# Three transformer layers on one core: pairs of tiles pipelined through all layers

**Profile.** The page is one execution under the profiler, slowest core; times in us unless marked ns, Lnnn a source line. Parts: engine busy times, 40 slices in busy tenths (PEclk is TensorE's granted clock), DMA queues, the critical chain, the costliest instruction groups (busy, mean ns, idle before and its releaser), DMA issues.

```text
span 509.3 us, 8382 instructions
## 1 busy us (share of the span) xinstructions
PE 384.4 (75%) x3153; PEld 259.8 (51%) x3153; DVE 308.9 (61%) x1124; ACT 117.4 (23%) x201; POOL 170.2 (33%) x175
## 2 busy tenths in 40 slices
PE   2988848537699757979785378896799767987797
PEld 2655537436588633348543145464449433455336
DVE  5494675773677664577858977998311354565411
ACT  1021100001023311200026433321231204763130
POOL 4279485908464626001237000001103014052103
PEclk9989777766799966985597555555799867999899
DMA  8970550104101110000520000000000000000001
GB/s 195 239 171 0 98 103 11 13 0 89 24 9 14 14 14 0 1 0 1 135 58 0 0 1 2 1 2 0 2 0 1 1 1 0 1 3 2 0 1 46
DMA packets 30472, 15.98 MB, mean 31 GB/s; under 512 B 22232, under 2 KB 29152, under 8 KB 30352
## 3 DMA queue, kind: packets, MB, share of 16 engines
q1 hardware_dynamic: 29644, 14.01, 13.5%
q10 hardware_dynamic: 788, 1.44, 1.2%
HBM read 13.62 MB, written 1.81 MB: 30 GB/s over the span
## 4 chain that ended last, share of the span: by engine, by line
PE 53%; DVE 30%; issue 6%; DMA 4%; ACT 4%; SPq 2%; POOL 1%; POOLq 0%; DVEq 0%; ACTq 0%
PE ps L293 10%; PE ps L294 9%; PE ps L530 7%; PE ps L387 6%; PE ps L676 5%; PE ps L306 4%; PE ps L442 3%; PE ps L558 2%; DVE fcol L742 2%; DVE xmT L882 2%; DVE RD L760 2%; DMA o_scratch<-xn 2%; PE ps L545 2%; DMA vexp<-ada_w_dram 2%; DVE rowmax L970 2%
## 5 line engine op out<-in xcount | busy, mean ns | idle before, releaser
L1292 POOL TENSOR_TENSOR x<-x,delta 128x144 f32<-128x144 f32 x48 | 23.5, 489 | 178.9 <-DVE delta L1015 92.0
L1337 POOL TENSOR_TENSOR hT<-qkv 128x2304 f32<-128x2304 f32 x8 | 44.1, 5513 | 4.9 <-ACT qkv L1170 4.9
L293 PE MATMUL ps<-xmT,w 128*128 128x512 f32 (+1 forms) x60 | 35.4, 675 | 9.7 <-DVE xmT L882 9.7
L530 PE MATMUL ps<-hT,ident 128*128 128x256 f32 x144 | 42.0, 458 | 0.0
L676 PE MATMUL ps<-w,hT 128*128 128x144 f32 (+1 forms) x240 | 39.8, 332 | 0.0
L1371 POOL COPY vexp<-qkv 32x144 f32<-32x144 f32 x64 | 24.0, 374 | 43.5 <-ACT qkv L1170 39.8
L970 DVE TENSOR_REDUCE rowmax<-ps 128x16 f32<-128x512 f32 (+1 forms) x24 | 14.4, 601 | 39.1 <-PE ps L530 24.1
L676 PEld LDWEIGHTS ps<-w,hT 128*128 128x128 f32 (+1 forms) x240 | 36.8, 225 | 2.3 <-issue 1.6
L530 PEld LDWEIGHTS ps<-hT,ident 128*128 128x128 f32 x144 | 33.7, 240 | 6.4
L306 PE MATMUL ps<-M,ident 64*64 64x64 f32 (+31 forms) x128 | 18.9, 276 | 23.9 <-DVE M L745 23.6
L306 PEld LDWEIGHTS ps<-M,ident 64*64 64x64 f32 x128 | 14.8, 197 | 38.8 <-DVE M L745 35.6
(11 more groups left out here) (165 smaller groups left out, 796.7 us busy)
## 6 DMA issues: line engine op xcount, KB each, us to landing
gates<-g_scratch SPq DMA_DIRECT2D x12, 288.0 KB, 5.7
kexp<-rot_w_dram SPq DMA_DIRECT2D x1, 2560.0 KB, 24.5
vexp<-ada_w_dram SPq DMA_DIRECT2D x3, 540.0 KB, 12.8
w<-fc_w_dram SPq DMA_DIRECT2D x2, 432.0 KB, 5.7
w<-fc_w_dram SPq DMA_DIRECT2D x2, 360.0 KB, 8.1
wq<-qkv_w_dram SPq DMA_DIRECT2D x2, 324.0 KB, 5.2
x<-x_in_dram SPq DMA_DIRECT2D x2, 288.0 KB, 7.6
o_scratch<-xn SPq DMA_DIRECT2D x32, 18.0 KB
```

What stands on the lines that cost most here:

```text
L293: pe.matmul(dst, lhs(0, k0), rhs(0, k0), start=True, stop=False)
L530: mm = pe.matmul(ps[:, t % 2, 0:HEADS * HEADS], ident[:, :], prod_slot[t % 2][:, d * HEADS * HEADS:(d + 1) * HEADS * HEADS], start=d == 0, ...
L1337: g.tensor_tensor(prod_slot[t % 2].rearrange("p (d h k) -> p d h k", d=DH, h=HEADS), q_.unsqueeze(3).to_broadcast([P, DH, HEADS, HEADS]), ...
```

**Old kernel.**

- median of 3 runs: 510.8 us (507.62 to 512.49)
- profiled execution, its time and its span: 511.11 us, 509.3 us
- busy in the span: TensorE, its weight load, VectorE: 384.4, 259.8, 308.9 us
- busy in the span: ScalarE, GpSimd: 117.4, 170.2 us
- mean granted TensorE clock: 0.786
- chain that ended last, by engine: TensorE 53%, VectorE 30%, issue 6%, DMA 4%, ScalarE 4%

**Reference program.**

```python
# a layer (shift, scale and gate come from silu(cond) @ ada_w + ada_b)
x = x + gate_msa * attention(layernorm(x) * (1 + scale_msa) + shift_msa)
x = x + gate_mlp * (gelu(mod(layernorm(x)) @ fc1_w + fc1_b) @ fc2_w + fc2_b)   # 144 -> 576 -> 144
# layer 0: per token, over heads
attn = softmax(einsum('nthd,ntkd->nthk', q * scale, k)); out = einsum('nthk,ntkd->nthd', attn, v)
# rotation ahead of layer 2
U, _ = qr(P)                       # P is 144 x 64
R = expm(skew(silu(cond) @ W.T + b))    # one 64 x 64 matrix for each sequence
z = x @ U;  x = x + (z @ R - z) @ U.T
```

**Modification.** The phases are replaced by one sequence of 24 attention steps (three layers of eight tiles). Work outside attention goes by pairs of tiles, and tables say in which step a pair's MLP normalisation (XC_AT), fc1, fc2 and next QKV stand. PSUM banks are dealt anew: scores use bank 0, transposed probabilities to projection bank 3, the exponential banks 1 and 2. The application of layer normalisation moves from VectorE to ScalarE, the scaling of layer 0's head outputs from GpSimd to VectorE. fc1 takes 256 columns at a time where it took 512. The other engines' programs are reordered in the same way.

```diff
-ROW2 = P
-CH_STATS, CH_APPLY = 1, 1
-CH_L0 = [(1, 1, 1), (1, 1, 1), (1, 1, 1), (1, 1, 1), (1, 1, 1), (1, 1, 1), (1, 1, 1), (1, 1, 1),
-         (1, 0, 1), (1, 0, 1), (1, 0, 1)]
-CH_L1 = 2
-EXPM = 5 + SQUARINGS
-EXPM_AT = [(), (), (), (), (0, 1), (2, 3), (4, 5), (6, 7), (8,), (9,), ()]
-def share(steps, i, places):
-    return steps * (i + 1) // places - steps * i // places
+ROW2 = R + 2
+KN = NB * HT
+TILES = NB * T
+STEPS = TILES + 4
+CH_START = 3
+CH_AT = [(1, 1, 1)] * 8 + [(2, 2, 1), (1, 2, 2), (2, 3, 2), (2, 3, 2), (2, 3, 2), (2, 3, 2), (2, 3, 2)]
+PIVOTS_AT = next(s for s in range(len(CH_AT)) if CH_START + sum(map(sum, CH_AT[:s + 1])) >= PAIR_STEPS)
+SQUARE_SETS = 2 * SQUARINGS - 1
+EXPM_SETS = 5 + SQUARE_SETS
+EXPM_AT = [(), (), (), (0, 1), (2, 3, 4), (5, 6, 7), (8, 9, 10), (11, 12, 13)]
...
+def lagged(pairs, in_first, later):
+    at = [None] * STEPS
+    for k in pairs:
+        at[2 * k + (in_first if k < HT else later)] = k
+    return at
+XC_AT = lagged(range(KN), 4, 3)
+FC1_AT = lagged(range(KN), 5, 4)
+FC2_AT = lagged(range(KN), 6, 5)
+QKV_AT = lagged(range(1, KN), -2, -1)
...
+        N_SUM = HEADS * HEADS
+        EX = (1, 2)
+        def fc1_banks(k):
+            return (6, 4) if k < 2 else (6, 1)
+        def xc_bank(k):
+            return 6 if k < 2 else 2
+        def fc2_bank(k):
+            return 6 if k < 1 else 2
         cf = [1.0 / factorial(i) for i in range(9)]
-        EX0, EX1 = (3, 4), (5, 6)
         K_ACT = 3
...
+            def pair_products(lhs, rhs):
                 for first in range(2):
                     for i in range(8):
                         for p in range(2):
                             m = (first ^ p) * 8 + i
                             row = slice(R * p, R * p + R)
-                            mm = pe.matmul(ps[row, banks[m // 8], (m % 8) * R:(m % 8 + 1) * R],
+                            mm = pe.matmul(ps[row, EX[m // 8], (m % 8) * R:(m % 8 + 1) * R],
                                            lhs(row, m), rhs(row, m), start=True, stop=True)
-                        if (first, i) != (1, 7):
...
+            def sum_products(t):
+                pe.wait_ge(qk_prod, t + 1)
+                if t >= 1:
+                    pe.wait_ge(sub_done, t)
+                    pe.wait_ge(weights_set, t)
+                if t >= 2:
+                    pe.wait_ge(heads_out, t - 1)
+                src = qk_home(t)
+                for d in range(DH):
+                    mm = pe.matmul(ps[:, 0, 0:N_SUM], ident[:, :], src[:, d * N_SUM:(d + 1) * N_SUM],
+                                   start=d == 0, stop=d == DH - 1)
+                mm.then_inc(s_ps, 1)
...
+            def scores(s):
+                k = s // 2
+                pe.wait_ge(q_sb, k - HT + 1)
+                pe.wait_ge(k_act, k - HT + 1)
+                pe.wait_ge(k_dve, k - HT + 1)
+                pe.wait_ge(sub_done, s)
+                if s == T:
+                    pe.wait_ge(heads_out, T - 2)
+                for c in range(2):
+                    for b in range(B):
...
+            def probs_transpose(s):
+                pe.wait_ge(exp_done, s + 1)
+                pe.wait_ge(gated1, s)
+                for g in range(4):
+                    mm = pe.transpose(ps[:, 3, g * P:(g + 1) * P], probs[:, s % 2, g * P:(g + 1) * P], ident[:, :])
+                mm.then_inc(pT_ps, 1)
...
+            def fc1(k, first, stop):
+                n = k // HT
+                pe.wait_ge(mod_c, k + 1)
+                if k < 2:
+                    pe.wait_ge(qkv_sb, T)
+                else:
+                    pe.wait_ge(ex_fin, 1)
+                for m in range(first, stop):
+                    if m >= 2:
+                        pe.wait_ge(gelu_done, MC * k + m - 1)
+                    elif k >= 1:
+                        pe.wait_ge(gelu_done, MC * k)
+                    rows = min(P, MLP - P * m)
+                    chunked(ps[0:rows, fc1_banks(k)[m % 2], 0:PT_],
+                            lambda kc, k_: w1[0:k_, n % 2, kc, m * P:m * P + rows],
+                            lambda kc, k_: xmT[0:k_, kc, pair_cols(k)]).then_inc(h_ps, 1)
...
+            for s in range(T):
+                k = s // 2
+                a_ch, b_ch, c_ch = CH_AT[s]
+                if s % 2 == 0 and k + 1 < HT:
+                    project_qkv(k + 1)
+                if FC2_AT[s] is not None:
+                    fc2(FC2_AT[s], (0,))
+                chain(a_ch)
+                if FC1_AT[s] is not None:
+                    fc1(FC1_AT[s], 0, MC)
+                if FC2_AT[s] is not None:
+                    fc2(FC2_AT[s], (1,))
+                sum_products(s)
+                chain(b_ch)
+                if s == 0:
+                    rotation_generators()
+                if 1 <= s < NB:
+                    modulation(s)
+                if XC_AT[s] is not None:
+                    transpose_c(XC_AT[s])
+                expm_here = EXPM_AT[s]
+                for e in expm_here[0:1]:
+                    expm(e)
+                if s >= 2:
+                    o_transpose(s - 2)
+                for e in expm_here[1:2]:
+                    expm(e)
+                if s >= 2:
+                    project(s - 2)
+                if s % 2 == 1 and k + 2 < HT:
+                    transpose_a(k + 2)
+                if s == T - 1:
+                    transpose_a(HT)
+                for e in expm_here[2:]:
+                    expm(e)
+                chain(c_ch)
+                if s == T - 1:
+                    project_qkv(HT)
+            for s in range(T, TILES):
+                k = s // 2
+                a_ch, b_ch, c_ch = CH_AT[s] if s < len(CH_AT) else (0, 0, 0)
+                first = s < T + 2
+                if s % 2 == 0:
+                    if FC1_AT[s] is not None:
+                        fc1(FC1_AT[s], 0, 2)
+                    chain(a_ch)
+                    if s > T:
+                        probs_transpose(s - 1)
+                    if FC2_AT[s] is not None:
+                        fc2(FC2_AT[s], (0,))
+                    if first:
+                        o_transpose(s - 2)
+                    if s > T:
+                        values(s - 1)
+                    qk_transpose(k)
+                    if FC2_AT[s] is not None:
+                        fc2(FC2_AT[s], (1,))
+                    chain(b_ch)
+                    if FC1_AT[s] is not None:
+                        fc1(FC1_AT[s], 2, MC)
+                    if k + 1 >= 2 * HT and k + 1 < KN:
+                        rot_transpose(k + 1)
+                    if first:
+                        project(s - 2)
+                    if s > T:
+                        o_transpose(s - 1)
+                    if k + 1 >= 2 * HT and k + 1 < KN:
+                        rot_project(k + 1)
+                    if s > T:
+                        project(s - 1)
+                    if k + 1 >= 2 * HT and k + 1 < KN:
+                        rot_turn(k + 1)
+                    chain(c_ch)
+                    scores(s)
+                    if k + 1 >= 2 * HT and k + 1 < KN:
+                        rot_back(k + 1)
+                    if XC_AT[s] is not None:
+                        transpose_c(XC_AT[s])
+                else:
+                    if first:
+                        o_transpose(s - 2)
+                    if FC2_AT[s] is not None:
+                        fc2(FC2_AT[s], (0,))
+                    chain(a_ch)
+                    if first:
+                        project(s - 2)
+                        transpose_a(k + 1)
+                        fc1(FC1_AT[s], 0, 2)
+                    probs_transpose(s - 1)
+                    if FC2_AT[s] is not None:
+                        fc2(FC2_AT[s], (1,))
+                    if k + 1 < KN and not first:
+                        transpose_a(k + 1)
+                    if FC1_AT[s] is not None and not first:
+                        fc1(FC1_AT[s], 0, 2)
+                    values(s - 1)
+                    if k + 1 < KN:
+                        project_qkv(k + 1)
+                    chain(b_ch)
+                    scores(s)
+                    if FC1_AT[s] is not None:
+                        fc1(FC1_AT[s], 2, MC)
+                    o_transpose(s - 1)
+                    if XC_AT[s] is not None:
+                        transpose_c(XC_AT[s])
+                    project(s - 1)
+                    chain(c_ch)
+            last = TILES - 1
+            fc1(KN - 2, 0, 2)
+            probs_transpose(last)
+            fc1(KN - 2, 2, 3)
+            values(last)
+            fc1(KN - 2, 3, MC)
+            o_transpose(last)
+            project(last)
+            fc2(KN - 2, (0, 1))
+            transpose_c(KN - 1)
+            fc1(KN - 1, 0, MC)
+            fc2(KN - 1, (0, 1))
...
+            def weigh_heads(t):
+                v.wait_ge(pv_prod, t + 1)
+                src = pv_home(t).rearrange("p (h d k) -> p h d k", h=HEADS, d=DH)
```

(273 more changed lines are left out.)

1236 lines of the change are left out of this document (512 added, 724 removed).

**Outcome.** Change in run time: +22.4%.

The changed kernel takes 625.9 us at the median (622.59 to 628.72) against 511.6 us before: a ratio of 1.2245, 95% interval 1.2146 to 1.2345. It is 114 us slower. The profiled execution spans 622.5 us.

What follows compares the result with a forecast made beforehand. It added up each engine's work, with idle TensorE (125 of 509 us) to fill: savings of 18, about 12, about 20 and perhaps 12 us, summed as 62, so 511 - 62 = 449 us, range 410 to 490.

Steps and rivals of the forecast that it cites:

- layer 1's attention and MLP: Layer 1: 102 us of TensorE and 90 of VectorE needed in 133 us, so about 20 us can go.
- 12 each from layer 0's MLP and from layer 2: Layer 0's MLP and QKV (60 us, TensorE 45.6): about 12 by filling holes; layer 2 with rotation and MLP: perhaps 12.
- Layer normalisation on ScalarE: Named as part of the change, layer normalisation going to ScalarE; no time was given for it.
- 112 us for what took 130: Layer 0's attention steps with the matrix exponential moved under them: 112 us expected instead of 130, 18 saved.
- GpSimd's 92 us of products: Layer 0's attention: GpSimd keeps two products a tile, 5.4 and 6.1 us, so eight steps cannot fall below 92 us.
- A clock that rises in attention: TensorE's granted clock, 0.56 in layer 1's attention before; a rise would give more than the forecast, no size given.
- The strongest way to slower: In-order engines: a pair's chain meets the single banks, layers 1 and 2 stretch to 20 us steps, about 520 us; slower 0.14.
- The single banks: One bank for scores, one from transposed probabilities to projection; expected to take back time and be met by a pair's chain.

**Why the prediction was wrong.**

**The main cause.** The forecast was 449 us, 410 to 490; the kernel took 625.9. It is 114 us slower than before (ratio 1.2245, 1.2146 to 1.2345) because the work of a pair now changes engines step by step, in strict program order, and TensorE stands while it does: its idle time rose from 125 to 226 us, its work only from 384 to 396. The largest shown parts, each from a run that takes one away: the application of layer normalisation, moved to ScalarE behind its exponentials and copies, costs 34 us (591.8 us with it on VectorE again); the pivot chain, the 67 dependent steps that orthogonalise `P`, costs 29 us more than before (leaving most of it out saves 115 us in the changed kernel and 86 in the one before); the last two tiles' head sums of layer 0, standing late in VectorE's program, cost 18 (608.3 us with them moved forward); ScalarE's changes of table between exponential and Gelu cost about 10 (616.1 us with a copy in place of Gelu). With the chain left out in both kernels the changed one is still 86 us slower (511.1 against 424.9), so the chain is not the main cause. With normalisation and heads mended as well, which gave 48 us where 34 and 18 add up to 52, 38 us remain (462.9 against 424.9).

**The step that failed: idle time of TensorE and VectorE taken for room.** The prediction added up what each engine has to do. It saw 102 us of TensorE and 90 of VectorE work in 133 us of layer 1's attention and MLP and took off 20 us, and it took 12 each from layer 0's MLP and from layer 2. The waits that make up the idle time had no place in the sum. A hole is a wait for a hand-off, and laying more work in adds hand-offs: normalise, transpose, modulate, matmul, Gelu, each once per pair where the phases made them once per four tiles. The change does reach layer 1's first scores 54 us earlier (228 against 282 us), with MLP work of layer 0 still to do; from there to the end it takes 394 us where the kernel before took 227. In layer 2, where no chain runs, a pair of steps took 34 us with 24 us of TensorE work. The phases before had done the MLP of layer 1 (360 to 395 us), and the rotation, QKV and attention of layer 2, in 110 us, which is 27.5 a pair:

```profile
395.00:470.00 75.00, 56.63 (x632) 34.17 (x632) 39.41 (x107) 32.52 (x60) 17.92 (x45) 0.85 0.01 1
```

There was little to win, and the pairwise order lost it.

**Layer normalisation on ScalarE, counted as nothing.** The prediction named this move as part of the change and gave it no price. It is the dearest single move found, 34 us. ScalarE is busy only 190 of 622 us, but the pair waits for its place in ScalarE's program, not for ScalarE's time: in one hand-off of layer 2 TensorE stood 3.76 us for 1.6 us of normalisation on ScalarE, whose inputs had been ready for 7 us and which had itself just idled 1.96 us in front of an exponential. The run that gave the 34 us changed the engine and the place in its program together; none kept the work on ScalarE at an earlier place.

**The chain, missing from the sum.** The prediction had no term for it. The change leaves 40 of 67 steps to layer 1 and stacks most of them two or three in a row, with nothing of TensorE's between. Its broadcasts waited 85 us for VectorE, 35 before. Its cost in the kernel before, 86 us, was not seen either: 21 us of it are TensorE's idle time, 34 the broadcasts' own time, and 30 the rest of TensorE's work, which ran at a mean granted clock of 0.786 with the chain and 0.859 without. The stacking was not tested by itself.

**Layer 0's steps with the exponential, "112 us for what took 130".** From the first scores of layer 0 to its last the changed kernel takes 138 us (45.5 to 183.7), and the kernel before took 120 (37.5 to 157.2); GpSimd's 92 us of products did not set it. The later steps, of 20 to 25 us, mix sums, chain, exponential and MLP, and the seam into layer 1 takes another 45. No run took this stretch apart.

**"A clock that rises in attention".** Over the span it stayed (0.785 against 0.786). From layer 0's first scores to layer 1's it went from 0.78 to 0.86, from there to layer 2's from 0.67 to 0.68, and from there to the end from 0.93 to 0.82. At four pairs of layer 2 the fc1 matmuls behind a wait of 3.76 us ran at the lower of TensorE's two levels (0.50).

**"The strongest way to slower".** The mechanism was named, in-order engines and a pair's chain through normalisation and QKV, with steps of 20 us and about 520 us, and was given 0.14. It came, and larger: 31 us a step in layer 1, though 17 in layer 2. The single banks that the same sentence blamed are a small part of it: TensorE waited 4.9 us for the bank of layer 0's scores and 7.5 for fc2's, of 226 idle; the large waits are for data.

**What stays open.** The last 38 us were not taken apart. They stand between the kernel before and the changed one, both with most of the chain left out, and the changed one with normalisation and heads mended. In the profiled executions of these two TensorE's work is 14 us longer in the changed one and its idle time 19 us; ScalarE loads tables 31 times against 8. It reaches layer 1's first scores at 194 us against 233 and then takes 263 us to the end against 191, so the loss stands behind layer 0's attention. No run isolates half-width fc1, single banks or pairs instead of four tiles.

**What to carry to other kernels.**

Idle time of an engine is not room until it is known what ends each wait; work laid into it brings its own hand-offs, and in program order each one that the schedule does not cover stops the engine behind which everything queues. Before splitting phases into smaller pipelined pieces, count the hand-offs per piece, price each by the round trip seen in the timeline, and compare that with the idle time of the phases, stage by stage. Look above all at where in the other engines' programs the short, needed instruction stands: a free engine can still answer late.

**What the runs showed of the hardware.**

- A table load of ScalarE took 1283 ns in the mean of every group; alternating Gelu and exponential made 31 of them out of 8, and taking 21 away returned 10 us. The Trainium skill ("ScalarE activation tables: per-element evaluation and per-set limits", section "What a function is on this engine") gives the same 1283 ns between functions of different sets; the trace agrees.
- A wait of TensorE was followed by a lower clock. Behind a wait of 3.76 us the granted clock over the fc1 matmuls was 0.50 at each of four pairs, and the first two took 1.22 us; with the wait gone it was 1.00 at three of the four, where two took 0.59, and 0.50 at one. A pair of layer 2's steps needed 24.0 to 24.7 us of TensorE at granted clocks of 0.90 to 0.85, and 23.3 to 21.5 at 0.94 to 1.00.
- A chain of small dependent steps between TensorE and VectorE was dearer than TensorE's waits in front of it: 86 us of 511 for 35 us of waits. Of it, 34 us were the chain's own matmuls, and 30 us the rest of TensorE's work, which took 349 us at a mean granted clock of 0.786 with the chain and 319 us at 0.859 without.
- The heads of one tile (128x144) took 9.5 us from VectorE through DRAM and back to TensorE: from the start of the store at 234.0 us to the transposes at 243.5.
